# Sparsemax attention and a mixture of experts: one program order against a list-scheduled order per engine, other PSUM banks, first and last batch in two parts

### What does this kernel compute?

```python
x = layernorm(x + attn(x))          # x: (8, 512, 128) f32, no affine part
x = layernorm(x + ffn(x))

attn: qkv = x @ w_attn + b_attn     # 16 heads of 8 channels
      att = q @ k.T / sqrt(8), keys after the query set to -inf
      att = sparsemax(att)          # max(z - tau, 0); tau = max over k of (sum of the k largest - 1) / k
      y = (att @ v) @ w_proj + b_proj
ffn:  scores = softmax(x @ router_w)               # 8 experts
      sel = top 2 of scores + expert_bias
      out = swiglu(x; sw1, sw3, sw2) + sum over sel of scores[sel] * swiglu(x; w1[e], w3[e], w2[e])
swiglu(x; w1, w3, w2) = (silu(x @ w1) * (x @ w3)) @ w2   # all 128 wide
```

### What was edited?

Every engine gets its own order of work, made by a list scheduler from estimated durations and dependencies (`Plan`). The first and the last batch are split into units of two query tiles (batch 0: tiles 0 and 1, then 2 and 3; batch 7: tiles 2 and 3, then 0 and 1). Experts write to banks of their own (`u_ps`, `o_ps`; in the last batch also the score banks); all small results, the projections too, share `misc`. Scores have two banks instead of three, but short tiles are packed into one bank turn: 40 turns a batch instead of 64. x comes already transposed from the host, so the four transposes a batch go. The stacks are loaded in two groups of heads. A flagged tile's threshold is now tested with one pass before the Newton steps, instead of after three of them. Below is the core of the diff; the functions not shown are rewritten from batches to units without other changes.

```diff
-SBANKS = 3
+SBANKS = 2
...
+    def list_score_jobs(self):
+        jobs = []
+        if self.nt == QT:
+            for a in range(0, H, 2):
+                for hp in (a, a + 1):
+                    jobs.append([(hp, 3, 0)])
+                    jobs.append([(hp, 2, 0), (hp, 0, 3 * P)])
+                    if hp == a:
+                        jobs.append([(a, 1, 0), (a + 1, 1, 2 * P)])
+        elif self.first:
+            for hp in range(H):
+                jobs += [[(hp, 3, 0)], [(hp, 2, 0)]]
+        else:
+            for a in range(0, H, 4):
+                jobs += [[(a, 1, 0), (a + 1, 1, 2 * P)], [(a + 2, 1, 0), (a + 3, 1, 2 * P)],
+                         [(a + i, 0, i * P) for i in range(4)]]
+        return jobs
...
+def split(n):
+    return [(0, 2), (2, QT)] if n == 0 else [(2, QT), (0, 2)] if n == B - 1 else [(0, QT)]
...
+class Plan:
+    SIGNAL = 0.12
+    CROWDED = 1.4
...
+    def run(self):
+        for t in self.tasks:
+            for a in set(t.after):
+                self.by_item[a].then.append(t)
+                t.open += 1
+        engines = {t.engine for t in self.tasks}
+        idle_from = {e: 0.0 for e in engines}
+        waiting = {e: [t for t in self.tasks if t.engine == e and not t.open] for e in engines}
+        order = {e: [] for e in engines}
+        shared_until = {e: 0.0 for e in engines}
+        bank, left = 0.0, len(self.tasks)
+        holder = None
+        while left:
+            best = None
+            for e in engines:
+                for t in waiting[e]:
+                    start = max(idle_from[e], t.ready)
+                    if t.takes:
+                        if holder is not None:
+                            continue
+                        start = max(start, bank)
+                    key = (max(start, idle_from[e]), t.rank)
+                    if best is None or key < best[0]:
+                        best = key, t, start
+            assert best, (holder and holder.item, [t.item for e in engines for t in waiting[e]][:9])
+            _, t, start = best
+            us = t.us
+            if t.shares:
+                if any(f != t.engine and shared_until[f] > start + 0.1 for f in engines):
+                    us *= self.CROWDED
+                shared_until[t.engine] = start + us
+            end = start + us
+            t.start, t.end = start, end
+            waiting[t.engine].remove(t)
+            order[t.engine].append(t.item)
+            idle_from[t.engine] = end
+            if t.takes:
+                holder = t
+            if t.frees:
+                holder, bank = None, end + self.SIGNAL
+            left -= 1
+            for n in t.then:
+                n.open -= 1
+                n.ready = max(n.ready, end + t.lag + (self.SIGNAL if n.engine != t.engine else 0.0))
+                if not n.open:
+                    waiting[n.engine].append(n)
+        self.order = order
+        return order
...
+            for i, job in enumerate(x.score_jobs):
+                at = first_score(x) + i
+                last_use = [("DVE",) + every_score()[at - SBANKS]] if at >= SBANKS else []
+                grp = max(hp for hp, _, _ in job) // (H // GROUPS)
+                unit_task("PE", "scores", i, us=sum(0.055 * (qt + 1) + 0.1 for _, qt, _ in job), stage=-1000,
+                          after=[("SP", "load_stacks", n, grp)] + last_use)
+                unit_task("DVE", "scores", i, us=sum(0.133 * (qt + 1) + 0.077 * (CH if qt else CH - 1)
+                                                     for _, qt, _ in job), stage=0, place=0.01 * i,
+                          after=[("PE", "scores", u, i)])
+            share = x.nt / QT
+            piece = (20.0 * share + 1.5) / SORT_PIECES
+            for i in range(SORT_PIECES):
+                unit_task("DVE", "sort", i, us=piece, stage=-99, shares=i < SORT_PIECES - 2, after=[
+                    ("DVE", "scores", u, len(x.score_jobs) - 1)])
+            unit_task("PE", "count_short", us=0.1, stage=-990, takes=True,
+                      after=[("DVE", "sort", u, SORT_PIECES - 1)])
...
+                ahead_by = 3 if is_last(x) else 1
+                unit_task("PE", "up", j, us=0.87, stage=13, place=0.01 * j,
+                          after=[("ACT", "turn_x1", u)] + back("ACT", "up", ahead_by))
+                unit_task("ACT", "up", j, us=0.78, stage=13, place=0.01 * j,
+                          after=[("PE", "up", u, j)] + back("POOL", "gated", 2))
+                made = [("ACT", "up", u, j)] + back("PE", "down", LAG + 1)
+                if is_last(x):
+                    made = [unit_task("DVE", "product", j, us=0.45, stage=13, place=0.01 * j, after=made)]
+                    pool_us = 0.75 if k else 0.1
+                else:
+                    pool_us = 1.5 if k else 0.75
+                unit_task("POOL", "gated", j, us=pool_us, stage=13, place=0.01 * j, shares=True, after=made + (
+                    [("SP", "load_gates", u, x.halves.index(h))] if k else []))
+                unit_task("PE", "down", j, us=0.43, stage=13, place=0.01 * j - 0.02,
+                          after=[("POOL", "gated", u, j)] + ([("ACT", "copy_out", u - 1)] if u else []))
...
-        x_in = sb("x_in", [P, QT, C])
-        x_t = sb("x_t", [P, T])
+        x_t = [sb(f"x_t{i}", [P, T]) for i in range(2)]
...
+        u_ps = ps("u_ps")
+        o_ps = ps("o_ps")
         misc = ps("misc")
-        work = ps("work")
...
-        def banks_of_experts(b):
-            if b.n >= B - 2:
-                return s_ps[0], s_ps[1], s_ps[2]
-            return work, t_ps[0], t_ps[1]
...
+        def bank_of_up(i):
+            first = min(first_expert(y) for y in UNITS if is_last(y))
+            return u_ps if i < first else (u_ps, s_ps[0], s_ps[1])[(i - first) % 3]
...
+            def take_misc(*item):
+                at = misc_uses.index(item)
+                if at:
+                    pe.wait_ge(*released(*misc_uses[at - 1]))
...
-                    last = nc.tensor.transpose(work[:, t * P:(t + 1) * P], x_in[:, t, :], ident[:])
...
+            def load_stacks(sp, n, grp):
+                p = n % 2
+                if n < 2:
+                    sp.wait_ge(rows_of_ones, n + 1)
                 else:
+                    y = units_of(n - 2)[-1]
+                    sp.wait_ge(t_ready, first_job(y) + len(y.jobs) // GROUPS * (grp + 1))
+                size = H // GROUPS
+                first = grp * size * HD
+                heads = slice(grp * size * T, (grp + 1) * size * T)
                 def spread(stack, u, w, src):
+                    rows = stack[PARTS * u + w:KROWS:PARTS * PARTS, heads]
+                    sp.dma_start(rows.rearrange("d (h t) -> d h t", t=T), src).then_inc(stacks[p][grp], 16)
                 for part in range(PARTS):
                     if part == 0:
+                        sp.wait_ge(qk_read, 4 * n + 4)
                     elif part == 1:
+                        sp.wait_ge(second_parts, 2 * n + 2)
                     else:
+                        sp.wait_ge(third_parts, 2 * n + 2)
                     for other in range(PARTS):
+                        spread(q_st[p], part, other, parts[0][first:first + size * HD, part, :])
+                        spread(k_st[p], other, part, parts[1][first:first + size * HD, part, :])
...
+            def scores(pe, u, i):
+                x = UNITS[u]
+                p = x.p
+                at = first_score(x) + i
+                if at == 0:
                     pe.wait_ge(consts, CONSTS)
+                for grp in range(max(hp for hp, _, _ in x.score_jobs[i]) // (H // GROUPS) + 1):
+                    pe.wait_ge(stacks[p][grp], SPREAD * (x.n // 2) + SPREAD)
+                pe.wait_ge(s_free, at + 1)
+                bank = s_ps[at % SBANKS]
+                for hp, qt, col in x.score_jobs[i]:
+                    w = (qt + 1) * P
+                    nc.tensor.matmul(bank[:, col:col + w], q_st[p][0:KROWS, hp * T + qt * P:hp * T + qt * P + P],
+                                     k_st[p][0:KROWS, hp * T:hp * T + w], start=True, stop=False)
+                    last = nc.tensor.matmul(bank[:, col + w - P:col + w], ident16[:], mask_q[:, T - P:T], start=False,
+                                            stop=True)
+                last.then_inc(s_ready, 1)
...
+            def scores(dve, u, i):
+                x = UNITS[u]
+                at = first_score(x) + i
+                dve.wait_ge(s_ready, at + 1)
+                bank = s_ps[at % SBANKS]
+                if i == 0 and x.first == 0 and not (u and UNITS[u - 1].nt == x.nt == QT):
+                    nc.vector.memset(top[:, x.row(0, 0):x.row(0, 0) + x.count:x.nt, CH - 1, :], MASKED)
+                for hp, qt, col in x.score_jobs[i]:
+                    w = (qt + 1) * P
+                    count = CH if qt else CH - 1
+                    for k in range(count):
```

(246 more changed lines are left out.)

932 lines of the change are left out of this document (503 added, 429 removed).

### What does the profiler show before the change?

One profiled execution on the slowest core, in us unless ns is written; L12 is line 12 of the kernel. 1 busy time (PEld: TensorE's weight loads), 2 busy tenths in 40 slices (PEclk: granted clock), 3 DMA queues, 4 the chain that ended last, 5 costly groups with the idle time before them and its releaser, 6 DMA issues. The chain is left out here.

```text
span 864.6 us, 12890 instructions
## 1 busy us (share of the span) xinstructions
PE 619.3 (72%) x3780; PEld 357.1 (41%) x3781; DVE 641.6 (74%) x2613; ACT 374.0 (43%) x817; POOL 404.0 (47%) x555
## 2 busy tenths in 40 slices
PE   3572089259774997779778977897727986799575
PEld 1330044125343643554356435643415444456264
DVE  7499778986895789868987889689966989332132
ACT  2200037115631575347534753475303742476543
POOL 4200024222464535964488448844835329844233
PEclk9855559757988899999899989999967989989878
DMA  6320000210230003200230023002300020020020
GB/s 177 103 77 0 0 18 12 93 34 13 99 109 1 16 26 127 81 16 26 105 103 16 26 99 109 16 14 100 109 0 16 14 99 1 16 111 0 1 111 12
DMA packets 41629, 45.53 MB, mean 53 GB/s; under 512 B 4560, under 2 KB 39504, under 8 KB 39504
## 3 DMA queue, kind: packets, MB, share of 16 engines
q1 hardware_dynamic: 41552, 44.65, 15.4%
HBM read 23.14 MB, written 2.23 MB: 29 GB/s over the span
## 5 line engine op out<-in xcount | busy, mean ns | idle before, releaser
L994 DVE MAX8 top<-s_ps 128x8 f32<-128x64 f32 (+4 forms) x1920 | 312.3, 235 | 79.1 <-PE s_ps L729 77.6
L910 ACT ACTIVATE p_t<-t_ps 128x512 f32<-128x512 f32 x320 | 181.0, 596 | 84.6 <-PE t_ps L775 80.1
L727 PE MATMUL s_ps<-k_st,q_st 72*128 72x128 bf16 (+3 forms) x512 | 154.3, 343 | 29.5 <-DVE top L994 14.9
L638 POOL TENSOR_SCALAR_AFFINE_SELECT p_t<-p_t 128x512 f32<-128x512 f32 x128 | 98.0, 780 | 146.8 <-ACT p_t L910 141.6
L775 PE MATMUL t_ps<-q_st,k_st 75*128 75x384 bf16 (+3 forms) x512 | 122.6, 315 | 13.1 <-ACT p_t L910 10.2
L681 POOL TENSOR_TENSOR hid<-hid,gate 128x256 f32<-128x256 f32 x128 | 108.1, 845 | 43.5 <-DVE hid L1175 23.6
L667 POOL TENSOR_TENSOR hid<-silu,lin 128x256 f32<-128x256 f32 x108 | 102.8, 953 | 47.3 <-ACT lin L938 46.8
L729 PE MATMUL s_ps<-mask_q,ident 128*128 128x128 bf16 x512 | 115.7, 243 | 0.0
L788 PE MATMUL y_ps<-p_t,v_pad 128*32 128x512 f32 (+3 forms) x1024 | 97.4, 483 | 17.9 <-POOL p_t L638 17.9
L727 PEld LDWEIGHTS s_ps<-k_st,q_st 72*128 72x128 bf16 x512 | 53.3, 105 | 120.2 <-DVE top L994 82.1
L845 PE MATMUL t_ps<-hid,wd 128*128 128x256 f32 x216 | 72.3, 417 | 41.6 <-POOL hid L681 39.7
(11 more groups left out here) (149 smaller groups left out, 1022.1 us busy)
## 6 DMA issues: line engine op xcount, KB each, us to landing
gate<-gates_t SPq DMA_DIRECT2D x16, 1024.0 KB, 5.6
q_st<-parts SPq DMA_DIRECT2D x72, 128.0 KB
k_st<-parts SPq DMA_DIRECT2D x72, 128.0 KB
x_in<-in_L_attn_x SPq DMA_DIRECT2D x8, 256.0 KB, 2.6
x_res<-in_L_attn_x SPq DMA_DIRECT2D x8, 256.0 KB, 2.8
out<-f_summed SPq DMA_DIRECT2D x8, 256.0 KB, 2.2
wu<-in_L_ffn_w SPq DMA_DIRECT2D x1, 512.0 KB, 5.4
wv<-in_L_ffn_w SPq DMA_DIRECT2D x1, 512.0 KB, 6.3
```

Source lines behind the costliest of these rows:

```text
L638: last = nc.gpsimd.affine_select(out=on_diagonal, in_=on_diagonal, compare_op=ALU.is_ge, fill=0.0, base=0, pattern=[[0, 4], [1, P]], chann ...
L727: nc.tensor.matmul(bank[:, 0:w], q_st[p][0:KROWS, h * T + qt * P:h * T + qt * P + P], k_st[p][0:KROWS, h * T:h * T + w], start=True, stop= ...
L910: nc.scalar.activation(dst, src, ACT.Relu).then_inc(p_ready, 1)
L994: last = nc.vector.max(top[:, r, k, :], s_ps[(b.n * ROWSETS + r) % SBANKS][:, k:w:count])
```

### How fast was the old version?

| | before |
|---|---|
| median time | 868.15 us |
| profiled execution | 866.58 us, span 864.6 us |
| mean granted TensorE clock | 0.863 |
| TensorE busy (matmul) | 619.3 us, 72% |
| VectorE busy | 641.6 us, 74% |
| ScalarE busy | 374.0 us, 43% |
| GpSimd busy | 404.0 us, 47% |

### Faster or slower?

Run time went up by 7.2%.

The changed kernel takes 933.3 us in the median of four runs (923.6 to 939.9), against 868.0 us, 65 us more; the ratio is 1.0718 with a 95% interval of 1.0629 to 1.0807.

A forecast was written before the change was run, and what follows sets the result against it. VectorE was taken as nearest its limit, TensorE close behind, a batch lasting about one 90 us stretch. From 868 us, 45 for the periods, 5 for the head and 22 for the tail were subtracted: 796 us, range 755 to 835.

The forecast's parts named there:

- VectorE is the engine nearest its limit: Middle of the kernel: VectorE busy 75.9 and 78.5 us in 90 us stretches; the change leaves MAX8 and sort work alone.
- Its waits shrink: Middle: own banks, orders per engine and packed scores cut VectorE's waits; period 6 to 7 us shorter, 45 over seven.
- orders per engine stop one engine's list from holding another's: Middle: one of the reasons given for VectorE's shorter waits, with no size of its own.
- The head gains 5 us: Start of the kernel: about 5 us gained, as half the stacks suffice to begin and x needs no transposes.
- The tail gains 22 us: End: first half's attention and experts run under the second half's sort and router; at most 43 us, about 22 taken.
- The way to the other side: Misjudged tasks in fixed orders stall TensorE; 5 us more a batch, tail no shorter, about 900 us; slower: chance 0.10.
- chain of waits: Middle: the single misc bank adds waits that take back some of the gain; no size given.

### Why was the prediction wrong?

The prediction was 796 us, 72 us less than before; the kernel takes 933.3 us instead of 868.0, 65 us more.

**The main cause.** The plan lets VectorE's other tasks run between 18 pieces of a sort, but the kernel issues a sort of 23 to 30 us in one go. Residual, router and output sum, planned inside the sort, come after it. Until then their results hold the one bank `misc` (TensorE stood 12.55 us before it in the sort of batch 1); after it VectorE runs through the dependent steps with nothing between and waits for each (5.21, 3.70 and 3.39 us). With the sort issued in its pieces and the plan untouched the kernel takes 885.4 us: 48 of the 65 us are gone. In its trace the first three of five periods between sorts take 269.5 us instead of 301.3, as in the kernel before (269.2).

**VectorE is the engine nearest its limit, and its work stays the same.** Right: in five periods in the middle it is busy 371 us before and 370 us after.

**Its waits shrink, 6 to 7 us a period, 45 us in all, because each engine has its own order and its own banks.** Wrong, and the step that failed. The period grew from 88.6 to 98.4 us. The wait for scores, which the change was said to attack, stayed (44.9 and 48.4 us in five periods), and 41.3 us of waits on logits, residual and exponential came on top. The prediction took "orders per engine stop one engine's list from holding another's" as given. An engine with a list of its own still stopped at the first item that wasn't ready, and held what stood behind it: GpSimd waited 15.57 us for the input of an older batch's norm, which VectorE made only after its sort, with a mask behind it whose input had been ready for 12 us; TensorE waited 12.94 us for that mask, and VectorE 12.15 us for what followed. The Trainium skill, in "Trainium Architecture — The Big Picture", section "What this means for kernel authors", says that a matmul on TensorE doesn't hold up a copy on VectorE unless a semaphore is put between them. The trace agrees: these waits, and the 12.55 us before `misc`, are waits for semaphores, and the orders placed them. The defect could be read in the diff: the plan has 18 sort tasks, and the function that issues them returns for 17. I read both halves and didn't put them together.

**The head gains 5 us, since half the stacks suffice to begin and x needs no transposes.** Wrong by its sign: VectorE's first MAX8 starts at 32.5 instead of 29.2 us, and the sort of batch 1 at 183.9 instead of 153.4 us. Without the split of the first and last batch these are 31.6 and 155.8 us, so neither the half stacks nor the missing transposes brought a gain that is seen there. With the split and the sort in pieces the sort of batch 1 starts at 169.3 us.

**The tail gains 22 us, by running the first half of the last batch under the second half's sort.** Right in sign, mis-sized for the kernel as it is: from the start of the sort of batch 6 to the end it takes 268.1 us before and 262.1 after, 6 us less. With the sort in pieces it is 249.0 us, 19 less than before and near the forecast, and without the split 263.9 us, so the split itself brings 15 of the 19. The mismatch ate most of this term too.

**The way to the other side.** It was named, with 900 us and a tenth of the chance: estimated durations stall TensorE in a fixed order, with one small bank. Its conditions were partly right and its weight far too small. Longer durations didn't help: a plan with TensorE 1.25 times as long gave 940.3 us, and 928.3 us with the sort in pieces. The single bank has a price: added to the kernel before, with its own order, it gave 896.7 us, 28 us more. The prediction's sum names the bank's "chain of waits" but gives it no number of its own.

**The clock.** TensorE was busy 366.4 instead of 342.5 us in the five periods for nearly the same work, at a granted clock of 0.78 instead of 0.90. How much of the loss this makes isn't shown; no run here sets the clock alone. It doesn't explain the recovery either: with the sort in pieces the five periods have the same 0.78 and are 28 us shorter.

**What stays open.** The changed kernel with the sort in pieces is still 1.6% slower than the kernel before (interval 0.9 to 2.3%), and that is a balance of larger terms: in its trace it is 16 us longer until the sort of batch 1, 21 us longer in the last two of the five periods, and 19 us shorter from the sort of batch 6 on. The single bank is the likeliest reason for the 21 us: in the kernel before it costs 20 us over the five periods, 13 of them in the last two. But in the new order it wasn't taken away by itself. A lower granted clock is a rival (0.82 against 0.92 and 0.98 in the last two periods), and the two packed score banks weren't tried alone.

### What carries over to other kernels?

When a schedule is made by a plan, compare what the plan assumes of each task with what is issued for it: a task that can be interrupted in the plan must be so in the kernel, or be one task in the plan. Where each engine follows a fixed list, one long task in the wrong place became two losses here, the bank and the inputs that it withholds while it runs, and the chain that it leaves uncovered after. A shared bank with a strict order of turns should have a reader that is never behind a long task.

### What did the runs show of the hardware?

TensorE's granted clock was lower in the kernel after, and fell around its stalls. Here are stretches around the sort of batch 1 (from:to, length, busy us of TensorE, weight loads, VectorE, ScalarE, GpSimd, then granted clock, DMA share, GB/s):

```profile
182.00:188.00 6.00, 3.90 (x44) 1.94 (x36) 5.70 (x14) 1.03 (x3) 0.00 (x0) 0.82 0.21 58
184.00:186.00 2.00, 0.11 (x1) 0.11 (x2) 2.00 (x2) 0.00 (x0) 0.00 (x0) 0.97 0.24 67
188.00:194.00 6.00, 2.01 (x18) 0.73 (x18) 5.93 (x5) 1.40 (x4) 2.95 (x3) 0.50 0.24 67
196.00:207.80 11.80, 0.00 (x0) 0.02 (x1) 11.49 (x16) 0.00 (x0) 1.60 (x2) 0.50 0.18 49
207.80:214.00 6.20, 4.19 (x16) 3.44 (x17) 0.92 (x6) 1.73 (x4) 2.63 (x5) 0.50 0.14 42
```

The clock is at 0.97 from 184 to 186 us, in which TensorE is busy 0.11 us, and at 0.50, the 1.2 GHz level, from 188 us on. It is still there at 207.8 to 214 us, when the projection, transpose and logits run on which VectorE waits. Sixteen matmuls of `times_v` take 1.51 us at 192 us, at 0.50, against 0.86 us for the same sixteen at the full clock (1.00 between 181.0 and 182.3 us) ten microseconds earlier:

```profile
181.44 0.86 PE L1010 MATMUL y_ps<-p_t,v_pad 128*32 128x256 f32 x16
```

So a stall can lengthen the chain behind it as well. A stall isn't needed to keep the clock low, though: from 67.0 to 104.3 us TensorE is busy 31.6 of 37.3 us, and the granted clock is 0.50. The Trainium skill, in "TensorE: Matmul & The Clock Gate", Part 1, gives 1.2 GHz as the level of the idle array; the trace agrees, with 0.50 granted from 196.0 to 207.8 us, in which no matmul ran.

The same 23 sort instructions on VectorE took 23.4 us where GpSimd was busy 6.6 us meanwhile (batch 1), and 30.1 us where it was busy 28.3 us (batch 4). I hadn't expected how sensitive such a kernel is to the order alone: lists from the same program, with TensorE's durations scaled by 1.25, lie 43 us apart (885.4 and 928.3 us) with the same instructions.
